# Graph network and expert layer: expert stage in units of 1024 tokens, with the experts' matrices and the tokens split in the first stage

### What does this kernel compute?

```python
x = x + gnn(layernorm(x), adj, nodemask, ...)   # x (8, 1024, 128), adj (8, 1024, 1024); 5 layers:
#   m = h @ weight[l]; agg[j] = sum_i (adj[i, j] != 0) * m[i]; h = gru_cell(agg, h)
x = x + ffn(layernorm(x), Wr, br, W1, b1, W2, b2, gamma, beta)   # 8 experts, D = 128, F = 256
# ffn(z), for each batch:
routing_weights = softmax(mean(z, axis=1) @ Wr + br)     # one routing for a whole batch
...                                                      # scaled by capacity, softmax again
top_w, top_i = top_k(rw, 2); top_w = softmax(top_w)
h = gelu(z @ W1[e] + b1[e]); y = h @ W2[e] + b2[e]       # e: the two experts chosen
out = layer_norm(sum_k top_w[k] * y[k] + z, gamma, beta)
```

### Which lines change?

A unit of the expert stage is 1024 tokens (one expert, one block of hidden features), so a batch has four. There are two PSUM tiles of 1024 for the first product in place of four of 512; the Gelu is written back to the tile, and the rounding and the split read it there, scaled by the routing weight (the second weights were scaled before). The first product into a tile waits for the split that read it last. Both halves of the batch before are added in units 1 and 2 and normalised in units 2 and 3. GpSimd adds beta to x1 in the first stage, and at its beginning splits the matrices of all eight experts and stores them. In the last pair of the first stage the tokens of the first six batches are loaded, turned, split and stored in twelve slots; those of the last two are turned in the first batch of the expert stage. gamma and beta are spread over the partitions by their loads.

```diff
-    UNITS = 2 * TOP_K * FB
+    UNITS = TOP_K * FB
...
+                    def zt_store(l, q):
+                        sp.wait_ge(zt_ready, SLOTS * (l - 1) + q + 2)
+                        sp.dma_start(zt_dram[2 * (l - 1) + q // 2][q % 2], zt_tile[q]).then_inc(zt_stored[q], 16)
+
...
                         pool.dma_start(batch(z_dram, b), z_nat[:]).then_inc(x1z_stored, 16)
+                        nc.gpsimd.tensor_tensor(xbuf[lane][:], xbuf[lane][:], beta_all[:].unsqueeze(1).to_broadcast([P, KB, D]), ALU.add).then_inc(beta_added, 1)
+                        pool.wait_ge(beta_added, b + 1)
+                        detach(pool)
+                        pool.dma_start(batch(x1_dram, b), xbuf[lane][:]).then_inc(x1z_stored, 16)
...
+                        if e > 0:
+                            pool.wait_ge(we_stored, 64 * e)
+                        pool.dma_start(w_exp[:, 0:F], W1[e]).then_inc(we_loaded, 16)
+                        pool.dma_start(w_exp[:, F:2 * F].rearrange("p (c d) -> p c d", d=D),
+                                       W2.rearrange("e (c p) d -> e p c d", p=P)[e]).then_inc(we_loaded, 16)
+                        pool.wait_ge(we_loaded, 32 * e + 32)
+                        nc.gpsimd.tensor_copy(w_exp_hi.bitcast(F32R), w_exp).then_inc(we_step, 1)
+                        pool.wait_ge(we_step, 2 * e + 1)
+                        nc.gpsimd.tensor_tensor(w_exp_lo.bitcast(F32R), w_exp, w_exp_hi, ALU.subtract).then_inc(we_step, 1)
+                        for j in range(2):
+                            pool.dma_start(w_split_dram[e][:, j, 0:F], w_exp_hi[:, j * F:(j + 1) * F]).then_inc(we_stored, 16)
+                        pool.wait_ge(we_step, 2 * e + 2)
+                        for j in range(2):
+                            pool.dma_start(w_split_dram[e][:, j, F:2 * F], w_exp_lo[:, j * F:(j + 1) * F]).then_inc(we_stored, 16)
+                    pool.wait_ge(we_stored, 64 * E)
+                    pool.wait_ge(params_loaded, 96)
+
                     with pool.Fori(0, PAIRS - 1) as p:
...
                             gates(s, t, q, very_first, turn_result)
+                        if turns_z:
+                            pe.wait_ge(z_tile_loaded[lane_of(q)], 16 * l)
+                            pe.wait_ge(nat_ready, s + 3)
+                            for k in range(HK):
+                                tr = nc.tensor.transpose(ps_t[h][:, k * P:(k + 1) * P], z_tile[lane_of(q)][:, h * HK + k, :], ident[:])
...
+                        if last and edge == "" and not isinstance(l, int):
+                            act.wait_ge(zt_turned, SLOTS * (l - 1) + q + 2)
+                            act.wait_ge(zt_stored[q], 16 * l)
+                            nc.scalar.activation(zt_tile[q][:, 0:HW].bitcast(F32R), ps_t[h][:], ACT.Copy).then_inc(zt_high, 1)
...
+                        if last and edge == "" and not isinstance(l, int):
+                            dve.wait_ge(zt_high, SLOTS * (l - 1) + q + 1)
+                            nc.vector.tensor_tensor(zt_tile[q][:, HW:2 * HW].bitcast(F32R), ps_t[h][:], zt_tile[q][:, 0:HW],
+                                                    ALU.subtract).then_inc(zt_ready, 1)
...
-            w_raw = [sb(f"w_raw{i}", [P, TOP_K, 2 * F]) for i in range(2)]
-            w_hi = [sb(f"w_hi{i}", [P, TOP_K, 2 * F], F32R) for i in range(2)]
-            w_lo = [sb(f"w_lo{i}", [P, TOP_K, 2 * F], F32R) for i in range(2)]
-            z_in = [sb(f"z_in{i}", [P, KB, D]) for i in range(2)]
+            w_sel = [sb(f"w_sel{i}", [P, TOP_K, 2, 2 * F], F32R) for i in range(2)]
+            zt = [sb(f"zt{i}", [P, 2, 2, HW], F32R) for i in range(2)]
+            zt_last = [sb(f"zt_last{i}", [P, 2, 2, HW]) for i in range(2)]
...
-            act_out = [sb(f"act_out{i}", [P, HW]) for i in range(4)]
-            g_hi = [sb(f"g_hi{i}", [P, HW], F32R) for i in range(4)]
-            g_lo = [sb(f"g_lo{i}", [P, HW], F32R) for i in range(4)]
+            g_hi = [sb(f"g_hi{u}", [P, 2, HW], F32R) for u in range(UNITS)]
+            g_lo = [sb(f"g_lo{u}", [P, 2, HW], F32R) for u in range(UNITS)]
...
+                def refill(bt):
 
                     i, parity = bt
-                    for k in range(TOP_K):
-                        e = sp.value_load(expert_row[0:1, bass.ds(k * B + number(bt), 1)], min_val=0, max_val=E - 1)
-                        sp.dma_start(w_raw[parity][:, k, 0:F], W1[e]).then_inc(w1_loaded[parity][k], 16)
-                        sp.dma_start(w_raw[parity][:, k, F:2 * F].rearrange("p (c d) -> p c d", d=D),
-                                     W2.rearrange("e (c p) d -> e p c d", p=P)[e]).then_inc(w2_loaded[parity], 16)
-
-                def refill(bt):
-
-                    i, parity = bt
-                    sp.wait_ge(w1_split, 2 * number(bt) + 2)
+                    sp.wait_ge(l1_done, UNITS * number(bt) + UNITS)
                     detach(sp)
-                    sp.wait_ge(w2_split, 2 * number(bt) + 2)
-                    gather((i + 1, parity))
-                    sp.wait_ge(zt_done, 2 * number(bt) + 2)
-                    sp.dma_start(z_in[parity][:], batch(z_dram, number(bt) + 2)).then_inc(z_in_loaded[parity], 16)
+                    tokens((i + 1, parity))
+                    gather_first((i + 1, parity))
+                    sp.wait_ge(y_mm, 2 * number(bt) + 2)
+                    detach(sp)
+                    gather_second((i + 1, parity))
 
...
-                def whole_half(bt, h):
-                    deviations(bt, h)
-                    add_beta(*((bt, 1) if h == 0 else (following(bt), 0)))
-                    finish(bt, h)
+                for n in range(2):
+                    pool.wait_ge(z_last_done[n], 1)
+                    nc.gpsimd.tensor_tensor(xbuf[n][:], xbuf[n][:], beta_all[:].unsqueeze(1).to_broadcast([P, KB, D]), ALU.add).then_inc(xb_last_done, 1)
+
+                def whole_batch(bt):
+                    for h in range(2):
+                        deviations(bt, h)
+                        finish(bt, h)
 
                 with pool.Fori(0, B // 2 - 1) as i:
                     for parity in range(2):
-                        whole_half((i, parity), 0)
-                        split_first_weights((i + 1, parity))
...
                 def first_product(bt, u):
 
-                    h, k, f = u // 4, u // 2 % 2, u % 2
-                    if u % 4 == 0:
-                        pe.wait_ge(zt_split, 2 * number(bt) + h + 1)
-                    if u in (0, 2):
-                        pe.wait_ge(w1_split, 2 * number(bt) + k + 1)
-                    w_h, w_l = (w[bt[1]][:, k, f * P:(f + 1) * P] for w in (w_hi, w_lo))
-                    z_h, z_l = zT_hi[:, half(h)], zT_lo[:, half(h)]
-                    nc.tensor.matmul(ps_l1[u % 4][:], w_h, z_h, start=True, stop=False)
-                    nc.tensor.matmul(ps_l1[u % 4][:], w_h, z_l, start=False, stop=False)
-                    nc.tensor.matmul(ps_l1[u % 4][:], w_l, z_h, start=False, stop=True).then_inc(l1_done, 1)
+                    i, parity = bt
+                    k, f = u // FB, u % FB
+                    if u == 0:
+                        pe.wait_ge(zt_loaded[parity], 16 * i + 16)
+                    if f == 0:
+                        pe.wait_ge(w1_loaded[parity][k], 16 * i + 16)
+                    if not (is_first(bt) and u < 2):
+                        pe.wait_ge(g_split, UNITS * number(bt) + u - 1)
+                    w_h, w_l = (w_sel[parity][:, k, 0, s * F + f * P:s * F + (f + 1) * P] for s in range(2))
+                    for h in range(2):
+                        z_h, z_l = zt[parity][:, h, 0, :], zt[parity][:, h, 1, :]
+                        nc.tensor.matmul(ps_l1[u % 2][:, h, :], w_h, z_h, start=True, stop=False)
+                        nc.tensor.matmul(ps_l1[u % 2][:, h, :], w_h, z_l, start=False, stop=False)
...
                 def second_product(bt, u):
 
-                    h, k, f = u // 4, u // 2 % 2, u % 2
-                    if u in (0, 2):
-                        pe.wait_ge(w2_split, 2 * number(bt) + k + 1)
+                    i, parity = bt
+                    k, f = u // FB, u % FB
+                    if u == 0 and not is_first(bt):
+                        pe.wait_ge(y_copied, 2 * number(bt))
+                    if u == 0:
+                        pe.wait_ge(w2_loaded[parity], 16 * TOP_K * i + 16 * TOP_K)
                     pe.wait_ge(g_split, UNITS * number(bt) + u + 1)
-                    w_h, w_l = (w[bt[1]][:, k, F + f * P:F + (f + 1) * P] for w in (w_hi, w_lo))
-                    nc.tensor.matmul(ps_y[h][:], w_h, g_hi[u % 4][:], start=(u % 4 == 0), stop=False)
-                    nc.tensor.matmul(ps_y[h][:], w_h, g_lo[u % 4][:], start=False, stop=False)
-                    mm = nc.tensor.matmul(ps_y[h][:], w_l, g_hi[u % 4][:], start=False, stop=(u % 4 == 3))
-                    if u % 4 == 3:
-                        mm.then_inc(y_mm, 1)
```

(153 more changed lines are left out.)

236 lines of the change are left out of this document (106 added, 130 removed).

### What does the profiler show before the change?

One profiled execution on the slowest core, in us unless ns is written; L12 is line 12 of the kernel. 1 busy time (PEld: TensorE's weight loads), 2 busy tenths in 40 slices (PEclk: granted clock), 3 DMA queues, 4 the chain that ended last, 5 costly groups with the idle time before them and its releaser, 6 DMA issues. The chain is left out here.

```text
span 866.1 us, 12669 instructions
## 1 busy us (share of the span) xinstructions
PE 801.3 (93%) x3711; PEld 653.2 (75%) x3711; DVE 662.4 (76%) x1392; ACT 460.1 (53%) x722; POOL 291.3 (34%) x293
## 2 busy tenths in 40 slices
PE   4899999999999999999999999999999978887883
PEld 2688888887788888887888888888888867665662
DVE  5788767778976776888776778866666666899897
ACT  2444444486344445863444468544444327988872
POOL 5226000006870000089500001840000033788886
PEclk9899999999999999999999999999999967999997
DMA  9922223122612223134213221221001028464433
GB/s 304 331 93 86 68 90 108 68 92 68 206 67 91 98 78 115 61 97 157 91 67 109 91 96 55 91 68 37 18 18 36 0 74 230 141 180 142 121 91 92
DMA packets 73375, 89.29 MB, mean 103 GB/s; under 512 B 4404, under 2 KB 57094, under 8 KB 73350
## 3 DMA queue, kind: packets, MB, share of 16 engines
q1 hardware_dynamic: 68870, 76.51, 27.2%
q0 software_dynamic: 2880, 10.49, 4.0%
q10 hardware_dynamic: 1600, 2.00, 0.6%
HBM read 74.44 MB, written 14.55 MB: 103 GB/s over the span
## 5 line engine op out<-in xcount | busy, mean ns | idle before, releaser
L454 PE MATMUL ps_agg<-a_mat,nat_hi 128*128 128x512 f32 x640 | 251.2, 392 | 0.0
L454 PE MATMUL ps_agg<-a_mat,nat_lo 128*128 128x512 f32 x640 | 249.6, 390 | 0.0
L454 PEld LDWEIGHTS ps_agg<-a_mat,nat_hi 128*128 128x128 f32 x640 | 120.6, 188 | 24.9
L454 PEld LDWEIGHTS ps_agg<-a_mat,nat_lo 128*128 128x128 f32 x640 | 120.5, 188 | 24.8
L718 DVE SCALAR_TENSOR_TENSOR cand<-ps_hn,bias_hh,cand 128x512 f32<-128x512 f32 x80 | 60.0, 750 | 74.3 <-ACT cand L604 73.8
L635 ACT ACTIVATE hT_hi<-hT 128x512 fp32r<-128x512 f32 x64 | 40.5, 632 | 139.7 <-DVE hT L760 139.7
L391 POOL DMA_DIRECT2D x_dram<-xbuf x6 | 5.7, 943 | 317.9 <-DVE xbuf L684 317.9
L620 ACT ACTIVATE cand<-cand,bias_ih 128x512 f32<-128x512 f32 x80 | 58.0, 725 | 97.0 <-DVE cand L721 97.0
L604 ACT ACTIVATE cand<-ps_r,bias_rz 128x512 f32<-128x512 f32 x80 | 55.0, 688 | 81.8 <-PE ps_r L472 80.8
L768 DVE TENSOR_TENSOR hT_lo<-hT,hT_hi 128x512 fp32r<-128x512 f32 x64 | 48.1, 752 | 43.8 <-ACT hT_hi L635 43.8
L472 PE MATMUL ps_in<-agg_hi,w_cur 128*128 128x512 f32 x160 | 70.1, 438 | 0.0
(11 more groups left out here) (204 smaller groups left out, 1758.1 us busy)
## 6 DMA issues: line engine op xcount, KB each, us to landing
a_raw<-in_adj_dram SPq DMA_DIRECT2D x52, 512.0 KB, 3.3
w_cur<-wc_dram SPq DMA_DIRECT2D x38, 384.0 KB, 3.6
a_next<-in_adj_dram SPq DMA_DIRECT2D x12, 512.0 KB, 7.1
xn<-in_x_dram SPq DMA_DIRECT2D x8, 512.0 KB, 3.9
xbuf<-in_x_dram POOLq DMA_DIRECT2D x8, 512.0 KB, 4.3
z_in<-z_dram SPq DMA_DIRECT2D x8, 512.0 KB, 4.3
w_raw<-in_L_ffn_W_dram SPq DMA_DIRECT2D x32, 128.0 KB, 2.2
z_res<-z_dram SPq DMA_DIRECT2D x8, 512.0 KB, 4.6
```

The costliest lines, as they stand in the source:

```text
L454: mm = nc.tensor.matmul(ps_agg[h][:], part[lane][:, k, :], a_mat[lane][:, k, half(h)], start=(k == 0 and part is nat_hi), stop=(k == KB - ...
```

### How fast was the old version?

| what | us |
|---|---|
| median of the measured runs (865.71 to 867.52) | 866.36 |
| span of the profiled execution | 866.1 |
| TensorE busy, 520 to 690 us (first stage) | 169.62 of 170 |
| VectorE, ScalarE, GpSimd busy, 520 to 690 us | 121.58, 85.01, 32.04 |
| granted TensorE clock, 700 to 720 us (router) | 0.50 to 0.56 |
| TensorE busy, 760 to 780 us (expert stage) | 16.67 of 20 |
| VectorE, ScalarE, GpSimd busy, 760 to 780 us | 18.41, 16.87, 16.88 |
| expert stage, VectorE: split of tokens, mean of one (two a batch) | 0.66 |
| expert stage, VectorE: split of second weights (two a batch) | 0.66 |
| expert stage, VectorE: add of z; statistics, four blocks; aggregation, four blocks | 0.68; 0.87; 0.38 |
| expert stage, GpSimd: split of first weights; add of beta (two each a batch) | 0.94; 1.28 |
| expert stage, GpSimd: first step of a deviation | 0.23 |
| expert stage, TensorE: 60 transposes of tokens, busy in all | 9.4 |

### What did the forecast say?

The expert stage, with VectorE and GpSimd each about nine tenths busy, was taken to set most of the change. Period +6, fill +18 less tail 8, transposes +5, router and loads -3 gave +18: 884 us, range 868 to 897.

### Faster or slower?

The edit cost 1.5% of the run time.

The kernel after the change takes 880.14 us (median of 4 runs, 877.3 to 882.43), the one before 866.94 us in the same runs: a ratio of 1.015 [1.012, 1.018]. The forecast was 884 us, range 868 to 897, slower.

A forecast was written before the change was run, and what follows sets the result against it.

The forecast's parts named there:

- longer period of the expert stage: Expert stage: time per batch rises from 16.86 to 17.9 us; six periods at +1.0 give +6 us.
- slower fill, less the shorter tail: Expert stage's ends: slower filling and later first norms cost +18 us, of which the shorter tail returns 8.
- transposes in the first stage: First stage: 12 groups of four transposes on a TensorE busy for 169.6 of 170 us cost +5 us.
- router and first loads: Before the expert stage: the router and first loads get shorter, -3 us.
- VectorE would idle about 4 us a batch in front of the norm of half 1: Expert stage: half 1's norm starts about 5.4 us after half 0's ended, with one 1.25 us split between.
- the way from one split through six matmuls, Gelu and copy to the next split: Expert stage, part of the period: 3.95 us, with matmuls 1.5 and Gelu and copy about 1.15 each.
- the 5.4 us from norm to norm: Expert stage, part of the period: from the end of half 0's norm on VectorE to the start of half 1's.
- GpSimd's loop over the experts would end in time: First stage: GpSimd's loop over eight experts should end before its next layer norm is due; no size given.
- The strongest way to the other side: Expert stage: waits overlap with splits, period about 13.5 us, some 20 us lost, kernel about 850; faster by over 0.2%: 0.14.

### Why was the prediction right in direction and near in size?

The main cause of the slower time is GpSimd's order in the expert stage: both halves of a batch are normalised one right after the other, but GpSimd finishes half 0 (it multiplies by gamma and adds x1) before it computes the inverse deviation of half 1. With only that order changed the kernel took 868.51 us in place of 880.14, equal to the kernel before (ratio 1.0004 [0.9991, 1.0017]). The slow-down itself stands outside the middle of the expert stage. By the profiles the seven batches after the first became 8.4 us faster, but the first stage grew by 9.6, the router by 1.9 and the tail by 9.2 us. The expert stage was meant to pay for that, and the order kept back 9.6 us of what it could have given.

The forecast of 884 us (880.14 measured) had this mechanism right, but its closeness is in good part luck. Its four terms, beside what the profiles show:

| term | forecast, us | measured, us |
|---|---|---|
| longer period of the expert stage | +6 | -8.4 |
| slower fill, less the shorter tail | +10 | +9.5 |
| transposes in the first stage (measured: the whole first stage) | +5 | +9.6 |
| router and first loads | -3 | +1.9 |
| sum | +18 | +12.6 |

The term of the period, the step that failed, was 14.4 us too high; the first stage and the router together were 9.5 us too low and covered most of it.

Point by point:

- *VectorE would idle about 4 us a batch in front of the norm of half 1.* Right in kind, somewhat less in size: it idles 3.0 to 3.1 us there in the steady part and 4.15 in the tail, and the changed order took 9.6 us from seven batches.
- *The period, the time from one batch to the next, would rise from 16.9 to 17.9 us.* Wrong: it fell to 15.4. The failure is in single durations that I took from the kernel before as if they belonged to the operations. The norm of four blocks was put at 1.97 us and took 1.1; the multiplication by gamma was put at 2.28 and took 1.28; the power at 1.34 and took 1.04. In the kernel before they had waited for each other. Twice 0.87, 1.0 and 0.3 taken from 17.9 give 14.9. The other 0.5 is the way from one split through six matmuls, Gelu and copy to the next split, put at 3.95 us: it took 4.58 (rows below), the products 1.9 of it and not 1.5, and at its end VectorE was still at the statistics. The half clock adds little: batches in which the clock fell last 15.46, 15.55 and 15.70 us, those in which it did not 15.40 and 15.35. (The sum's own parts give 3.8 for this way, and 5.1 for the 5.4 us from norm to norm; the rest is hand-overs that it does not list.)
- *The fill would cost 18 us and the shorter tail give 8 back.* The net of +10 was near (+0.3 for the first batch and +9.2 for the tail, 9.5 together), its places were not: the first batch came out almost level, and the tail grew where I had it shrink. It is longer because the previous batch's adds, statistics and both norms now stand between the last split (857.10 us) and the last batch's own add (867.60); before, that add started as the last split ended.
- *The first stage would lose 5 us to the transposes.* Right for the transposes: without them the kernel took 5.7 us less, and the slots, the half batches that the first stage works through, shrank from 8.67 to 8.18 us. Not foreseen was the rest of the 9.6 us. With beta added in the expert stage again the first stage was 5.5 us shorter, at the edges of its pairs, but the kernel before has similar collisions of its own there (one slot of the second pair takes 10.66 us in it, 9.88 in the changed kernel, 8.55 with beta moved back), so the edges cost some 2 us more than before. Another 2.1 us in the profiled run are collisions with the loop over the experts, which the other profiles don't have.
- *The router and the first loads would give 3 us.* Wrong in sign: +1.9. In both kernels the first expert matmul starts 0.50 us after the router's last product (719.73 and 731.24), so neither loads nor splits stood in that path, and there was nothing to win. An operation of the router's chain on 8 partitions took 2.5 us beside a beta add; with beta moved back the router took 9.82 us, as before (9.71).
- *GpSimd's loop over the experts would end in time.* Right: it ends at 131 us. When it was started some 46 us later it no longer did, and nothing was won.
- *The strongest way to the other side: waits that overlap, a period of VectorE's own work of 13.5 us, 850 us in all.* The period exists, the time does not: with the other order it is about 13.9 us, and the kernel takes 868.5. Even then the moved work and the tail take all of it back.

The way from split to split, at full clock (timeline of the kernel after; the split before it ended at 793.10):

```profile
793.14 0.50 PE L1147 MATMUL ps_l<-zt,w_sel 128*128 128x512 f32 x1 [0.32 <-DVE g_lo L1264]
...
795.00 1.09 ACT L1223 ACTIVATE ps_l<-ps_l,b_sel 128x1024 f32<-128x1024 f32 x1 [0.91 <-PE ps_l L1149]
...
796.28 1.12 ACT L1227 ACTIVATE g_hi<-ps_l,top_w_all 128x1024 fp32r<-128x1024 f32 x1 [0.20 <-ACT ps_l L1223]
...
797.68 1.28 DVE L1264 SCALAR_TENSOR_TENSOR g_lo<-ps_l,top_w_all,g_hi 128x1024 fp32r<-128x1024 f32 x1
```

In the expert stage the change is thus a gain of 8.4 us over seven batches as it was made, and of 17.9 us (117.13 to 99.19) with GpSimd's order changed. The tail takes 8 to 9 us of it, the transposes 5, and the first stage's collisions and the router the rest.

### What carries over to other kernels?

When two pieces of work that were spread over a period are moved together, write down for every engine the order in which it serves them: an in-order engine that finishes the first piece before it does the short step that the second piece waits for stalls the others, once per period and again in the tail. A duration from a profile contains the contention of its neighbours; before it goes into a sum for another order, look at its single instances and at its smallest value. Work that is moved off a crowded stage is free only if the stage that takes it has room on that engine: with only its four transposes taken out, a slot of the first stage, in which TensorE is busy for 168.8 of 170 us, took 8.18 us in place of 8.67.

### What did the runs show of the hardware?

VectorE and GpSimd hold each other up while one operation lasts. Timeline of the kernel before:

```profile
758.72 1.27 POOL L997 TENSOR_TENSOR x_res<-x_res,beta_all 128x512 f32<-128x512 f32 x1
...
758.88 1.97 DVE L1232 TENSOR_SCALAR res<-res,mvb,rstdb 128x128 f32<-128x128 f32 x4 [0.44 <-POOL rstdb L112]
...
760.77 1.29 DVE L1210 TENSOR_TENSOR g_lo<-act_out,g_hi 128x512 fp32r<-128x512 f32 x2
...
760.93 2.28 POOL L1007 TENSOR_TENSOR res<-res,gamma_all 128x512 f32<-128x512 f32 x1 [0.94 <-DVE res L1232]
```

The first block of this norm takes 1.2 us and the other three 0.34 each: it starts 0.16 us after GpSimd's add and goes on when that ends. Then the multiplication, 1.28 us alone, takes 2.28 us beside two splits that read both operands from SBUF. In the kernel after the split reads one operand from PSUM, runs beside the same multiplication (it starts at 786.51 us, the multiplication at 786.68), and both take their own 1.28 and 1.27 us. The Trainium skill, SBUF — State Buffer, section Who interferes with whom, says that a VectorE instruction with two SBUF inputs contends with a GpSimd instruction that reads SBUF, that one in a two-port mode, which tensor_scalar can enter, contends with GpSimd too, and that one with at most one SBUF input outside those modes doesn't. The rows here agree. How few elements it takes was new to me: in the router of the kernel after, two operations of 8 by 8 elements took 2.52 us beside an add of beta and 0.35 without it.

TensorE waited 1.90 us (the first row's idle time), worked on for 1.5 us with a matmul every 0.23 us, and then its matmuls started 0.43 us apart for about 3 us, which is the half clock (1.2 GHz); the mean granted clock from 780 to 800 us is 0.93. The same happened after waits of 1.96 and 1.87 us two and four batches later. Timeline of the kernel after:

```profile
777.81 0.50 PE L1147 MATMUL ps_l<-zt,w_sel 128*128 128x512 f32 x1 [1.90 <-DVE g_lo L1264]
...
780.11 0.63 PE L1165 MATMUL ps_y<-g_hi,w_sel 128*128 128x512 f32 x1
...
780.53 0.63 PE L1163 MATMUL ps_y<-g_hi,w_sel 128*128 128x512 f32 x1
```

With both deviations computed before either half is finished the clock did not fall between 760 and 840 us. The fall cost the kernel little: the batches that contain it lasted 15.46, 15.55 and 15.70 us, the two between them 15.40 and 15.35.
